# A decoder kernel: projections of four sequences at a time, and four lanes of two PSUM banks in place of two lanes of four

## The chip, the cores and the metric

The kernel runs on one core of a Trainium2 chip. The metric is the time of one execution on the device in microseconds (us). Five engines work side by side and meet in semaphores: PE (TensorE: matrix products, and transposes as products with an identity), DVE (VectorE), ACT (ScalarE), POOL (GpSimd) and SP, which here issues the DMAs. Each takes its instructions in the order in which they are written. PE writes to PSUM, which has eight banks of 512 fp32 columns for 128 partitions; DVE and ACT read it from there.

## The reference

Sixteen sequences of 128 tokens and 256 columns pass through six steps, each added to the running x after a layer norm:

```
x = x + attn0(ln(x))        # 32 heads of 64, window of 32 keys, rotary, a sink; softmax over 8 key heads' windows
x = x + xattn0(ln(x), ctx)  # 16 heads of 16, keys and values of ctx[b], rms norm of q and k
x = x + ffn0(ln(x))         # softmax over 64 experts' logits, best 8, weighted biases
x = x + attn1(ln(x))        # 32 heads of 8, softmax without mask, plus a memory term
x = x + xattn1(ln(x), ctx)  # products with a decay mask, SUMMED OVER ALL SEQUENCES in |.|: max(|sum|, 1)
x = x + ffn1(ln(x))         # 8 experts, the best 2 of each token, silu(gate) * up, down
```

The fifth step needs a sum over all sequences, so no sequence can enter it before all have left the fourth.

## The kernel before, in words

Three stages follow each other. The **first stage** takes each sequence through the first four steps and the products of the fifth; tokens lie on the partitions, 128 at a time. The **second** (`tensor_b`, `vector_b` and so on) finishes the fifth step, chooses the experts and scatters each token's row into a table in DRAM, sorted by expert. The **third** takes 39 blocks of 128 such rows through their expert and adds them to the output. Products that need fp32 accuracy are split: a number is a high half in fp16 plus a low half, and three fp16 products are added.

In the first stage two sequences run side by side in two *lanes*, u = 0 and 1. Lane u owns four PSUM banks, `ps{u}`, and one set of buffers (`big`, `ptf`, `qhl`, `xr`, ...). Eight *turns* of two sequences follow each other. What an engine does in a turn is cut into named pieces, and a table per engine (`TENSOR_TURN`, `VECTOR_TURN`, `SCALAR_TURN`, `POOL_TURN`) writes down the order of the two lanes' pieces; the table is the same in every turn.

A sequence's way through a turn begins with its *front*: layer norm of x (L1452, L1459 on `xin`), transposes of x and ctx on PE (L977, L978), the split of x's columns (L1472, L1476), keys, values and queries of attn0 as fp16 products (`keys`, `values`, `queries`; L948, tiles `wk`, `wv`, `wq`, with the bias as a product with `spread`), the rotary turn of q and k on DVE (L1486 to L1498 for k; L1516, L1517, L1527, L1528 for q), and their low halves (L1503, L1508, L1532). The keys, values and the two products of xattn1 of ctx come later in the turn (`of_context`, tiles `cT`, L1611, L1612, L1629, L1635).

Four softmaxes follow, one of attn0, one of xattn0, two (`3a`, `3b`) of attn1. Each has 2048 columns per lane, in two halves of two banks: scores on PE, maxima on DVE (L1542 or L1642), exponentials on ACT (L1301 or L1305), 16 transposes on PE (L1046), a high half on ACT (L1311), a low half on DVE (L1563), and the product with the values on PE (L944). With four banks both halves of the scores stand in PSUM together. The softmax of attn0 also divides by its sums on DVE (L1554 to L1557).

SP loads x and ctx of the next turn, keeps the normed columns for the second stage (`normed`), and at the start, behind the constants, clears the 19.5 MB table `scratch` with ten DMAs (L919).

Of the kernel before, what the change touches and what calls it, by code (L numbers as in the profile page):

```python
# [16 lines left out]
P = 128  # L29
# [45 lines left out]
MEMBER = {m: (f, k, len(ms)) for f, ms in FAMILIES.items() for k, m in enumerate(ms)}


def at(name, it, u):
# [5 lines left out]

TURNS = NSEQ // 2
TENSOR_TURN = """  # L90
1:T01 1:a50 0:tr1 1:a51 0:a7 1:a52 1:a53 0:pkk 1:a60 0:pk1 0:c10 0:c11 1:a61 0:T10 0:T11 1:kv1 0:pv1 0:pv1z
1:tr1 1:a7 0:atr 1:pkk 0:prj 1:pk1 1:c10 1:c11 0:tr2 0:a15 1:T10 0:a16 1:T11 0:a17 1:pv1 1:pv1z 0:tr3 1:atr
0:a19 1:prj 1:tr2 1:a15 0:pk3 1:a16 1:a17 0:memp 0:c3a0 1:tr3 0:c3a1 1:a19 0:T3a0 0:T3a1 1:pk3 0:pv3a 0:pv3az
0:c3b0 1:memp 0:c3b1 1:c3a0 1:c3a1 0:T3b0 0:T3b1 0:pv3b 0:pv3bz 1:T3a0 1:T3a1 0:tr4 0:mx1 0:mx2 1:pv3a 1:pv3az
1:c3b0 1:c3b1 0+a0 0+a1a 1:T3b0 0+a1b 1:T3b1 0+a1c 1:pv3b 1:pv3bz 0+a20 0+a21 1:tr4 1:mx1 1:mx2 0+a22 0+a23
1+a0 1+a1a 1+a1b 1+a1c 0+a3m 0+a30 0+a31 0+a32 0+a33 1+a20 1+a21 1+a22 1+a23 0+T00 0+T01 1+a3m 1+a30 1+a31
1+a32 1+a33 0+a50 0+a51 0+a52 0+a53 0+a60 0+a61 1+T00 0+kv1
"""
# [11 lines left out]
0:o0b 1:s01 0:o0d 1:n00 1:n01 0:a6v 1:l00 0:kvv 0:n1 0:kvp 0:xT1 1:l01 0:a7k 1:o0b 0:a7v 1:o0d 0:a8 0:a7q  # L110
0:s10 0:s11 1:a6v 0:l10 0:l11 1:kvv 1:n1 1:kvp 1:xT1 0:a11 1:a7k 1:a7v 0:a12 1:a8 1:a7q 0:a13 0:n2 1:s10 0:xT2
1:s11 0:a15v 0:a15t 0:a16v 1:l10 0:a17v 1:l11 0:n3 1:a11 0:xT3 1:a12 0:a19v 1:a13 0:a19e 1:n2 1:xT2 1:a15v
1:a15t 1:a16v 0:pk3v 1:a17v 0:mv 1:n3 1:xT3 0:s3a0 0:s3a1 1:a19v 1:a19e 0:l3a0 0:l3a1 1:pk3v 0:a22a 0:s3b0
1:mv 0:s3b1 1:s3a0 1:s3a1 0:l3b0 0:l3b1 0:a22b 0:n4 0:xT4 1:l3a0 1:l3a1 0:a32v 0+l0 1:a22a 0+n0 1:s3b0 0+a0v
1:s3b1 0+k0 1:l3b0 1:l3b1 1:a22b 0+v0 1:n4 0+k0l 1:xT4 0+q1 1:a32v 1+l0 1+n0 0+q2 1+a0v 0+q3
# [3 lines left out]
FIRST = {"l0", "n0", "a0v", "k0", "v0", "k0l", "q1", "q2", "q3", "q4", "ql0", "ql1", "a0", "a1a", "a1b", "a1c", "a20",  # L119
         "a21", "a22", "a23", "a3m", "a30", "a31", "a32", "a33", "T00", "T01", "a50", "a51", "a52", "a53"}  # L120


def all_turns(eng, own, order, stages, turn, later=None, before=()):

    order = [(int(item[0]), item[1] == "+", item[2:]) for item in order.split()]
    assert sorted((u, name) for u, _, name in order) == sorted((u, n) for u in (0, 1) for n in stages)
    turn[:] = [0, 0]
    for u, ahead, name in order:
        if ahead:
            if before and name == before[0]:  # L130
                before[1]()
                before = ()
            if later and name not in FIRST:
                later()
                later = None
            stages[name](u)
    if before:
        before[1]()
    if later:
        later()  # L140
    for it in range(TURNS - 1):
        for u, ahead, name in order:
            turn[u] = it + 1 if ahead else it
            stages[name](u)
    for u, ahead, name in order:
        if not ahead:
            turn[u] = TURNS - 1
            stages[name](u)


def program(nc, a, out):
    with ExitStack() as ctx:
# [15 lines left out]
        def two(name, shape, dt=F32):  # L168
            return [sb(f"{name}{u}", shape, dt) for u in range(2)]
# [1694 lines left out]
```

## Time and profile before

| | us |
|---|---|
| median of 3 runs (lowest, highest) | 1772.84 (1771.69, 1775.52) |
| span of the profiled execution | 1772.1 |
| until the first product of the front | 26.3 |
| a turn of two sequences, middle of the run | 173.9 |
| second stage | 136.7 |
| third stage | 199.3 |

The profiled execution has no time of its own beside its span, 1772.1 us from the first to the last instruction; what lies around it is the 0.7 us to the median. Stage borders are read from SP: turns from the loads of x, the second stage from the loads of `normed`, the third from the loads of table rows. "PEclk" is TensorE's granted clock as a share of 2.4 GHz; its levels are 1.0 and 0.5 (1.2 GHz), and what lies between is a mean over both. Busy shares are of the stretch named.

### The profile page before, as it was taken

Reading aid. Unit: us, or ns where it says so; the run is one execution under the profiler, and the core shown is the slowest. Engines: PE = TensorE matmul, PEld = TensorE weight load, DVE = VectorE, ACT = ScalarE, POOL = GpSimd, SP = SyncE. Lnnn points to the kernel's source line nnn. Section 1 sums busy time; section 2 is a strip of 40 time slices with the busy share of each in tenths; the row PEclk is TensorE's granted clock in tenths of the full one; section 3 lists DMA queues with packets and bytes.
Section 4 is the critical chain, followed back from the end, with each engine's and each line's share of the span. In section 5 each row is a group of like instructions: output and inputs, shape, how many; then the busy total and the mean of one; then the engine's idle time right before and its main releaser. Section 6 shows DMA issues by size and latency. Waiting matters only on the chain.

```text
span 1772.1 us, 35749 instructions
## 1 busy us (share of the span) xinstructions
PE 1328.7 (75%) x14566; PEld 1008.5 (57%) x14566; DVE 1261.0 (71%) x2529; ACT 656.5 (37%) x1533; POOL 213.0 (12%) x375
## 2 busy tenths in 40 slices
PE   3786778677867886788678768876876656549996
PEld 2574557465646664566457645765665544426664
DVE  5776787679767877787778777967896759643332
ACT  3233523343334333424342443234333433223442
POOL 1010001000100010001000100010001014533333
PEclk9796689678957786878688868876898669869998
DMA  9920000000000000000000000000000036223332
GB/s 315 334 68 1 5 17 2 0 13 8 2 1 19 3 1 1 19 2 1 1 19 2 1 1 19 2 1 1 8 2 1 4 139 209 85 69 59 58 61 40
DMA packets 51216, 70.48 MB, mean 40 GB/s; under 512 B 4912, under 2 KB 46576, under 8 KB 49520
## 3 DMA queue, kind: packets, MB, share of 16 engines
q1 hardware_dynamic: 43904, 58.83, 10.4%
q0 software_dynamic: 7152, 9.38, 3.2%
q8 instruction: 118, 1.93, 0.5%
q14 instruction: 42, 0.34, 0.1%
HBM read 34.52 MB, written 33.67 MB: 38 GB/s over the span
## 4 chain that ended last, share of the span: by engine, by line
PE 42%; DVE 38%; ACT 12%; issue 4%; DMA 2%; POOL 1%; SPq 0%; DVEq 0%; POOLq 0%
PE ps L944 21%; PE ps L948 12%; ACT big L1305 8%; PE ps L1046 5%; DVE ptf L1563 4%; DVE st L1642 3%; ACT ptf L1311 1%; DVE big L1557 1%; DVE ptf L1516 1%; DVE big L1517 1%; DVE st L1554 1%; DMA out<-ptf 1%; DVE xT L1581 1%; PE ps L969 1%; DVE bst L1452 1%
## 5 line engine op out<-in xcount | busy, mean ns | idle before, releaser
L1046 PE MATMUL ps<-ident,big 128*128 128x128 f32 x1024 | 197.7, 357 | 99.2 <-DVE big L1557 54.3
L1305 ACT ACTIVATE big<-ps,st 128x128 f32<-128x128 f32 x768 | 206.2, 402 | 135.1 <-DVE st L1644 135.1
L1046 PEld LDWEIGHTS ps<-ident,big 128*128 128x128 f32 x1024 | 161.0, 186 | 133.0 <-ACT big L1305 73.3
L1563 DVE TENSOR_TENSOR ptf<-ps,ptf 128x1024 f16<-128x1024 f32 x128 | 154.3, 1218 | 53.1 <-ACT ptf L1311 52.1
L1311 ACT ACTIVATE ptf<-ps 128x1024 f16<-128x1024 f32 x128 | 133.4, 1048 | 126.4 <-PE ps L1046 126.4
L1385 POOL TENSOR_TENSOR rstd<-mv,eps 128x1 f32<-128x1 f32 x80 | 17.5, 219 | 1213.7 <-DVE mv L1454 1213.7
L1642 DVE TENSOR_REDUCE st<-ps 128x8 f32<-128x1024 f32 x96 | 117.0, 1219 | 32.2 <-PE ps L944 31.7
L944 PE MATMUL ps<-wo,qhl 128*128 128x256 f32 x512 | 117.2, 385 | 0.6
L944 PEld LDWEIGHTS ps<-wo,qhl 128*128 128x128 f32 x512 | 95.7, 191 | 15.5 <-issue 1.9
L944 PE MATMUL ps<-experts,ptf 128*128 x312 | 100.8, 385 | 0.0
L948 PE MATMUL ps<-xT_h,wq_h 128*128 128x128 f16 x512 | 95.8, 228 | 0.0
L948 PE MATMUL ps<-xT_l,wq_h 128*128 128x128 f16 x512 | 95.1, 227 | 0.7 <-issue 0.7
L948 PE MATMUL ps<-xT_h,wq_l 128*128 128x128 f16 x512 | 95.3, 227 | 0.3 <-issue 0.3
L771 DVE TENSOR_TENSOR vall<-vall,ps 128x512 f32<-128x512 f32 x39 | 26.9, 688 | 89.4 <-ACT vall L569 89.4
L824 POOL DMA_INDIRECT out<-ptf x39 | 60.5, 1552 | 135.4 <-ACT ptf L581 120.1
L1386 POOL TENSOR_TENSOR rstd<-rstd,eps 128x1 f32<-128x1 f32 x112 | 64.7, 578 | 8.8
L948 PEld LDWEIGHTS ps<-k_h,qhl 32*128 32x128 f16 x2048 | 57.1, 101 | 13.0 <-issue 9.9
L969 PE MATMUL ps<-ident,xn 128*128 128x128 f32 x128 | 36.1, 375 | 37.2 <-DVE xn L1459 37.2
L948 PE MATMUL ps<-spread,b 64*128 64x512 f16 x80 | 34.1, 426 | 39.8 <-DVE qhl L1476 39.8
L948 PE MATMUL ps<-k_l,qhl 32*128 32x64 f16 x1024 | 58.9, 203 | 5.5 <-issue 5.5
L948 PEld LDWEIGHTS ps<-xT_h,wq_h 128*128 128x128 f16 x512 | 52.1, 102 | 16.6 <-issue 16.6
L948 PE MATMUL ps<-k_h,qhl 32*128 32x64 f16 x2048 | 59.8, 203 | 2.2 <-issue 2.2
(341 smaller groups left out, 3406.9 us busy)
## 6 DMA issues: line engine op xcount, KB each, us to landing
scratch<-blank SPq DMA_DIRECT2D x10, 1950.0 KB, 18.2
big<-in_gu SPq DMA_DIRECT2D x8, 1024.0 KB, 5.4
ptf<-scratch SPq DMA_DIRECT2D x39, 130.0 KB, 2.1
kf<-in_dn SPq DMA_DIRECT2D x8, 512.0 KB, 6.3
xin<-in_x SPq DMA_DIRECT2D x16, 128.0 KB, 2.1
cin<-in_ctx SPq DMA_DIRECT2D x16, 128.0 KB, 2.2
big<-in_wq SPq DMA_DIRECT2D x2, 1024.0 KB, 8.5
wo<-in_wo SPq DMA_DIRECT2D x1, 2048.0 KB, 13.7
```

What stands on the lines that cost most here:

```text
L771: tt(prod[j % 2], sil[j % 2], ps_up(j), ALU.mult).then_inc(sig("c_prod"), 1)
L824: pool.indirect_dma_start(out_rows, bass.IndirectOffsetOnAxis(ap=place, axis=0), row_out[j % 3], None, compute_op=ALU.add).then_inc(sig("l ...
L944: return pe.matmul(o, l, r, start=start, stop=stop)
L948: return pe.matmul(o, l, r, start=start, stop=False, skip_group_check=True)
L969: m = pe.transpose(ps_f(u, bank, P, k * P), src[u][:, k * P:(k + 1) * P], ident[:])
L1046: m = pe.transpose(ps_f(u, j // 4, P, (j % 4) * P), big[u][:, j * P:(j + 1) * P], ident[:])
L1305: m = f(big[u][:, c], ps_all[u][:, c], ACT.Exp, scale=scale, bias=st32[u][:, 3, j:j + 1])
L1311: f(pt_h[u][:, c], ps_all[u][:, c], ACT.Copy).then_inc(sig(f"pt{n}h{h}", u), 1)
L1386: pool.tensor_tensor(y, y, minus_half, ALU.pow).then_inc(sig(done, u), 1)
L1452: link(dve.bn_stats(bst[u][:], x))
L1563: S(u, tt(pt_l[u][:, c], ps_all[u][:, c], pt_h[u][:, c], ALU.subtract), f"pt{n}l{h}")
L1642: link(red(m_, p8, AX.X, ALU.max))
```

## The change

The first stage is cut in two: a *front* for all sequences, and a *middle* with the rest.

**Front.** Four groups of four sequences. The 2048 query and 512 key columns of a group are ten *pairs* of 2 x 128 weight columns (`f_pair`): the weights stand in PE, and 512 tokens (four sequences) move past them, 14 fp16 products of 512 columns per pair, into PSUM lane n % 2. DVE multiplies a pair by cos and by sin (`f_rotate`, 2 x 1024 columns), POOL adds and subtracts (`f_turn`, 2 x 512), ACT takes the high half (`f_high`, 1024), and DVE and POOL take the low half of one half each (`f_low`, 512). Values, keys and values of ctx, and the products of ctx with Wh are made for four sequences too, in PSUM lanes 2 and 3. All results go to DRAM (`q_kept`, `k_kept`, `v_kept`, `kT_kept`, `vp_kept`, `c_kept`), 34 MB in all. When all are stored (`front_done`), the middle begins.

**Middle.** Four lanes of two PSUM banks, four turns. A sequence's q, k, v, keys and values are loaded from DRAM. Each softmax is done a half at a time: the second half's scores wait for the first half's exponentials (or shifted scores), the second half's transposes for the first half's low half. POOL takes over the division in attn0's softmax (`normed0`, 2 x 1024 columns a sequence) and two additions to x of 256 columns; ACT takes over the copies of transposed columns and of attn0's output (L1581, L1568, L1662, L1695 before). Five tables (one for SP as well) list every piece of all four turns one by one. The clearing of `scratch` now stands behind the first loads of lane 3.

**Second stage.** Its x and its products of ctx come back from DRAM (`x_back`, `v_back`, 2 MB each). The rest is as before.

The tables' lines, and new code that the text speaks of (cut):

```diff
-VECTOR_TURN = """
-0:q4 1:k0 0:ql0 0:ql1 1:v0 1:k0l 0:s00 0:s01 0:n00 1:q1 1:q2 1:q3 0:n01 1:q4 1:ql0 1:ql1 0:l00 0:l01 1:s00
...
+VECTOR_ORDER = """
+0:s00 1:s00 2:s00 0:s01 0:l00 1:s01 0:l01 1:l00 0:t00 1:l01 2:s01 0:t01 1:t00 2:l00 2:l01 3:s00 1:t01 2:t00 0:a6 0:n1 2:t01
...
-        PS = [ctx.enter_context(nc.psum_tensor(f"ps{u}", [P, 4, 512], F32)) for u in range(2)]
+        PS = [ctx.enter_context(nc.psum_tensor(f"ps{u}", [P, 2, 512], F32)) for u in range(LANES)]
...
+            def f_pair(g, j):
...
+                if n >= 2:
+                    pe.wait_ge(sig("f_rot"), n - 1)
...
+                for a in range(2):
+                    o = PS[n % 2][:, a, :]
...
+                    mm(o, b0[:, cb + c:cb + c + P], ones[:], True, False)
+                    for k in range(KT_):
+                        m = mm3(o, w_h[:, k, c:c + P], w_l[:, k, c:c + P], fT_h[g % 2][:, k, :], fT_l[g % 2][:, k, :],
+                                False, k == KT_ - 1)
...
+            def f_turn(g, j):
...
+                pool.tensor_tensor(o[:, :, 0, :], t[:, 0, 0], t[:, 1, 1], ALU.subtract)
+                pool.tensor_tensor(o[:, :, 1, :], t[:, 0, 1], t[:, 1, 0], ALU.add).then_inc(sig("f_comb"), 1)
...
+            def f_rotate(g, j):
...
+                for i, table in enumerate((cosT, sinT)):
+                    m = tt(t[:, i].rearrange("p a s t -> p (a s) t"), p, table[:, None, :].to_broadcast([P, 8, T]), ALU.mult)
...
+            def load_c(u):
...
+                if seq(u) == LANES - 1:
+                    clear()
...
+            def load_kT(u):
+                sp.wait_ge(sig("pv0", u), at("pv0", turn[u], u))
+                move(kp[u], kT_kept[seq(u)], f"in{u}")
...
             def scores1(u, half):
...
                 if half == 0:
-                    W("qkT1", u)
                     W("qT1", u)
-                for j in range(8 * half, 8 * half + 8):
+                    pe.wait_ge(sig(f"in{u}"), 128 * (turn[u] + 1))
+                else:
+                    W("e10", u)
```

PE in the middle of a turn, before: xattn0 and attn1 of two lanes, `ps0` and `ps1`, where 16 transposes (L1046) of one lane stand in one piece and a lane's two halves of scores (`v_l<-v_h`, 8 each) close together.

```order
L1156 MATMUL ps1<-ident,lg1 64x128
L944 MATMUL ps1<-ebias,wt1 128x256
L944 MATMUL ps0<-mem,aT0 128x65 x4
L944 MATMUL ps0<-v_l0,v_h0 128x128 x8
L969 MATMUL ps1<-ident,xn1 128x128 x2
L944 MATMUL ps0<-v_l0,v_h0 128x128 x8
L944 MATMUL ps1<-wm,xT1 128x384 x2
L1046 MATMUL ps0<-ident,big0 128x128 x16
```

PE in the middle now, where `ps0` to `ps3` are four sequences, `vhl` holds the packed q and k of a lane, and L1236 are the transposes:

```order
L1236 MATMUL ps1<-ident,big1 128x128 x8
L1062 MATMUL ps0<-wx,xT0 128x256 x2
L1062 MATMUL ps2<-vp32,ptf2 128x9 x48
L1062 MATMUL ps3<-vhl3 128x128 x8
L1236 MATMUL ps1<-ident,big1 128x128 x8
L1273 MATMUL ps2<-ident,xn2 128x128 x2
L1285 MATMUL ps0<-identb,vhl0 128x128 x8
L1062 MATMUL ps3<-vhl3 128x128 x8
```

A lane's transposes come in eights, with three pieces of three other lanes between them, and so do its halves of scores.

DVE in the front part of a sequence before (turn and low halves of q stand among other work):

```order
L1516 TENSOR_TENSOR ptf0<-ps0,sinI 128x1024
L1517 TENSOR_TENSOR big0<-ps0,cosI 128x1024
L1472 TENSOR_TENSOR xT_l1<-ps1,xT_h1 128x2x128
L1476 COPY qhl1<-xT_h1 128x512
L1476 COPY qhl1<-xT_l1 128x512
L1527 TENSOR_TENSOR big0<-big0,ptf0 128x512
L1528 TENSOR_TENSOR big0<-big0,ptf0 128x512
```

DVE in the front now, one pair and the packing beside it (L1734 turns, L1740 is the low half, L1760 to L1765 pack ctx's keys):

```order
L1760 SCALAR_TENSOR_TENSOR kf0<-kf0,kr,rows 128x256 x2
L1764 CAST kpk<-kf0 128x32x32
L1765 TENSOR_TENSOR kpk<-kf0,kpk 128x32x32
L1709 BN_STATS fst<-xall 128x6 x4
L1712 BN_AGGR fmv<-fst 128x2 x4
L1734 TENSOR_TENSOR big0<-ps0,cosT 128x1024
L1734 TENSOR_TENSOR big0<-ps0,sinT 128x1024
L1740 TENSOR_TENSOR qst0<-ptf0,qst0 128x16x32
```

The subtraction and addition of L1527 and L1528 are gone from DVE; they are POOL's `f_turn`.

SP now, at the start of the middle (`vhl0<-kT_kept` are the keys of xattn0 for lane 0's first sequence):

```order
L930 DMA vp13<-vp_kept 128x544
L1050 DMA out_0<-blank 128x256
L1054 DMA scratch<-blank 128x15x260 x10
L930 DMA vhl0<-kT_kept 128x1024
L930 DMA xall<-q_kept 128x4096
```

The ten clearing DMAs stood behind the constants before and now stand ahead of the first keys of xattn0.

## Rows read from the trace of the kernel before

**Rows 1.** The page's first part: busy us, share of the span, instructions.
```profile
PE 1328.7 (75%) x14566; PEld 1008.5 (57%) x14566; DVE 1261.0 (71%) x2529; ACT 656.5 (37%) x1533; POOL 213.0 (12%) x375
```

**Rows 2.** Stretches: length, PE, PEld, DVE, ACT, POOL busy, PE clock, DMA share, GB/s.
```profile
34.80:87.00 52.20, 38.38 (x679) 30.77 (x677) 42.81 (x59) 11.30 (x16) 0.83 (x2) 0.80 1.07 331
569.20:743.10 173.90, 133.50 (x1633) 104.15 (x1633) 135.13 (x261) 66.57 (x162) 11.04 (x28) 0.78 0.02 6
604.00:613.00 9.00, 9.00 (x221) 8.07 (x221) 7.89 (x9) 1.97 (x2) 0.00 (x0) 0.50 0.02 5
1436.00:1572.70 136.70, 72.94 (x340) 55.71 (x340) 99.92 (x310) 39.61 (x68) 60.14 (x96) 0.79 0.45 155
1572.70:1772.00 199.30, 181.38 (x1170) 118.85 (x1170) 66.74 (x117) 73.23 (x157) 60.51 (x39) 0.95 0.33 53
```

**Rows 3.** DVE's groups in 569.2 to 743.1, by form: busy us, mean ns, idle.
```profile
L1557 DVE TENSOR_TENSOR big<-big,st 128x1024 f32<-128x1024 f32 x4 | 4.9, 1225 | 0.1
...
L1516 DVE TENSOR_TENSOR ptf<-ps,sinI 128x1024 f32<-128x1024 f32 x4 | 4.9, 1217 | 0.7 <-PE ps L948 0.7
...
L1581 DVE COPY xT<-ps 128x256 f32<-128x256 f32 x8 | 3.4, 422 | 2.5 <-PE ps L969 2.4
...
L1527 DVE TENSOR_TENSOR big<-big,ptf 128x512 f32<-128x512 f32 x4 | 2.7, 686 | 0.0
...
L1508 DVE TENSOR_TENSOR k_l<-kf,k_h 128x512 f16<-128x512 f32 x2 | 1.4, 686 | 0.0
...
L1695 DVE COPY wt<-ps 64x128 f32<-64x128 f32 x2 | 0.5, 273 | 0.0
...
L1689 DVE TENSOR_TENSOR sm<-sm 128x1 f32<-128x1 f32 x2 | 0.3, 160 | 0.1
```

**Rows 4.** The same stretch as Rows 2, of matmuls with tile wq_h, wk_h, wv_h, b in turn.
```profile
569.20:743.10 173.90, 12.11 (x128) 9.97 (x128) 0.00 (x0) 0.00 (x0) 0.78 0.02 6
...
569.20:743.10 173.90, 4.53 (x32) 3.43 (x32) 0.00 (x0) 0.00 (x0) 0.78 0.02 6
...
569.20:743.10 173.90, 5.70 (x16) 1.37 (x16) 0.00 (x0) 0.00 (x0) 0.78 0.02 6
...
569.20:743.10 173.90, 6.00 (x14) 1.32 (x14) 0.00 (x0) 0.00 (x0) 0.78 0.02 6
```

**Rows 5.** PE in order of time: start us, us, line, tiles, shapes, count.
```profile
26.26 0.29 PE L948 MATMUL ps<-xT_h,wk_h 128*128 128x128 f16 x1
...
32.36 0.60 PE L948 MATMUL ps<-wv_h,qhl 128*128 128x512 f16 x2
32.80 0.38 PE L948 MATMUL ps<-wv_l,qhl 128*128 128x512 f16 x1
```

**Rows 6.** POOL's and DVE's instructions of a line: ns lowest/median/highest.
```profile
L1386 POOL TENSOR_TENSOR rstd<-rstd,eps x112: 548/548/746, 19.0 to 1429.5; 128x1 f32<-128x1 f32 x112
...
L1385 POOL TENSOR_TENSOR rstd<-mv,eps x80: 189/191/279, 18.7 to 1429.2; 128x1 f32<-128x1 f32 x80
...
L1557 DVE TENSOR_TENSOR big<-big,st x32: 1224/1224/1226, 65.4 to 1315.0; 128x1024 f32<-128x1024 f32 x32
```

**Rows 7.** The chain of waits, one softmax of attn1: start us, us, what.
```profile
691.56 1.14 DVE st L1642
...
692.93 4.26 ACT big L1305 x16
...
697.23 1.79 PE ps L1046 x8
...
699.04 1.03 ACT ptf L1311
...
700.10 1.24 DVE ptf L1563
```

**Rows 8.** SP in order of time: start us, us of the issue.
```profile
34.79 51.76 SPq L919 DMA_DIRECT2D scratch<-blank  x10
87.02 6.35 SPq L932 DMA_DIRECT2D xin<-in_x  x1
```

More of the change, by code:

```diff
@@ L116 @@
-"""
[L119 to L148, printed above, removed]
+TENSOR_ORDER = """
@@ L151, in program, with in_order @@
+3:sn
+"""
+def in_order(order, stages, turn):
+    times = {}
+    for item in order.split():
+        u, name = int(item[0]), item[2:]
+        turn[u] = times.get((u, name), 0)
+        times[u, name] = turn[u] + 1
+        stages[name](u)
+    assert times == {(u, name): TURNS for u in range(LANES) for name in stages}, times
 def program(nc, a, out):
@@ new lines, in lane_buffers @@
+        def lane_buffers(make, lanes):
+            shapes = {"xr": [P, DM], "xn": [P, DM], "bst": [P, 6], "mv": [P, 2], "rstd": [P, 6], "xT": [P, KT_, T],
+                      "cT": [P, DM], "big": [P, 2048], "ptf": [P, 2048], "st32": [P, 4, 32], "af": [P, DM],
+                      "aT": [P, KT_, T], "sm": [P, 16]}
+            return {name: each(make, name, shape, F32, lanes) for name, shape in shapes.items()}
+        lane = lane_buffers(sb, range(2))
+        tri, route = sb("tri", [P, 2 * P], H16), sb("route", [P, 16 + NB + NE * NE])
@@ L936, in _, with rows_of_group @@
-            for u in range(2):
-                keep(u, TURNS - 1, slice(TURNS - 1, TURNS))
+            def rows_of_group(g):
+                b = g % 2
+                if g >= 2:
+                    sp.wait_ge(sig("f_ln"), g - 1)
+                    sp.wait_ge(sig("f_ct"), g - 1)
+                move(x4[b], A["x"][4 * g:4 * g + 4].rearrange("s p d -> p s d"), f"rows_in{b}")
+                move(c4[b], A["ctx"][4 * g:4 * g + 4].rearrange("s p d -> p s d"), f"rows_in{b}")
+            rows_of_group(0)
@@ new lines, in clear @@
+            def clear():
+                sp.dma_start(out[NSEQ], blank[:, 0:DM]).then_inc(sig("stored"), 16)
+                rows_of = scratch.rearrange("(c p) d -> p c d", p=P)
+                nothing = blank[:, None, :].to_broadcast([P, 15, RW])
+                for i in range(SLOTS // (15 * P)):
+                    sp.dma_start(rows_of[:, 15 * i:15 * i + 15, :], nothing).then_inc(sig("cleared"), 16)
+            in_order(SYNC_ORDER, {"kT": load_kT, "q": load_q, "x": load_x, "v": load_v, "c": load_c, "sx": store_x,
+                                  "sn": store_n}, turn)
@@ L1084, in a7 @@
+                S(u, m, name)
             def a7(u):
@@ new lines, in _ @@
+            for k in range(KT_):
+                m = f(wq_h[:, k, :], qst[k][:].rearrange("p l s a n -> p (l s a n)")[:, 0:4096].bitcast(F32), ACT.Copy)
+            m.then_inc(sig("act_began"), 1)
+            for g in range(GROUPS):
+                f_context(g)
+                f_high(g, 0)
+                f_values(g, 0)
+                f_high(g, 1)
+                f_high(g, 2)
+                f_high(g, 3)
+                f_squares(g)
+                f_values(g, 1)
+                f_high(g, 4)
+                f_columns(g)
+                f_high(g, 5)
+                f_products(g)
+                f_high(g, 6)
+                if g + 1 < GROUPS:
+                    f_rows(g + 1)
+                f_high(g, 7)
+                f_keys(g, 0)
+                f_high(g, 8)
+                f_keys(g, 1)
+                f_high(g, 9)
@@ L1366, in _ @@
+            in_order(SCALAR_ORDER, stages, turn)
             scalar_b(act, f)
@@ L1370, in _ @@
         def _(pool):
-            for n in range(2):
-                for b in (xT_h, xT_l, k_h, k_l):
-                    pool.memset(b[n][:], 0.0).then_inc(sig("zeros"), 1)
-            turn = [None, None]
-            own = Own(pool, "pool_own", PER["pool"])
+            own = Own(pool, "pool_own")
             link = own.link
@@ L1774, in _ @@
+            last_sum = []
+            in_order(VECTOR_ORDER, stages, turn)
+            own.wait()
+            for v, it in last_sum:
+                dve.wait_ge(sig("added", v), at("added", it, v))
             vector_b(dve, own)
```

1481 lines of the change are left out of this document (870 added, 611 removed), and 10 rows, old and new, of the table DONE.

## The prediction

> **What bounds the kernel now.** The page's first part comes first: PE is busy in 75% of the span and DVE in 71%, so no engine is full over the whole [rows 1]. Such a mean hides stages, so the busy times by stretch come next [rows 2]. In a turn of 173.9 us PE works 133.5 (77%) and DVE 135.1 (78%), PE at a mean clock of 0.78. Neither is full: two lanes wait for each other, and each time one engine works for both there is nothing for the other. In the third stage PE works 181.4 of 199.3 us (91%) at 0.95; that is what this PE reaches when nobody holds it up. Between 604 and 613 us it is busy 9.00 of 9.00 us, yet at 0.50: dense work alone does not give the high level here. Third, the groups of DVE and the tiles of PE in that turn say what leaves it [rows 3, 4]. Fourth, the chain of waits through one softmax shows its latency [rows 7], and SP's order shows what the start waits for [rows 8].
>
> The profiled span is 1772.1 us and the median 1772.84; the sum below is made on the span, with the 0.7 us added at its end.
>
> **What leaves the turn.** DVE, per turn of two sequences: L1516, and L1517 and L1532 that cost as much, 3 x 4.9; L1527 and its twin L1528, 2 x 2.7; so 20.1 us of turning q. L1557 goes to POOL, 4.9. L1581 goes to ACT, 3.4, and L1568, whose 4 copies of 512 columns I price as L1527, 2.7. With L1503 (2 of 1024 columns, 2.4) that is 33.5. Some twenty smaller groups of front and context, from L1508 (1.4) to L1695 (0.5), add 21.3. So 54.8 of 135.1 leave [rows 2, 3]; 80.3 stay, 40.2 us a sequence.
>
> PE: the tiles wq_h 12.1, wk_h 4.5, wv_h 5.7 and b 6.0 leave, 28.3 us [rows 4]; products of ctx and its transposes add an estimated 9. Of 133.5 us 96.5 stay, 48.3 a sequence at clock 0.78, or 37.7 if it were 1.0. ACT gets the copies and loses high halves; from 66.6 us a turn [rows 2] it stays near 33 a sequence, no bound. So PE is still the longest engine of the middle at the present clock, DVE close behind.
>
> **What the front adds.** DVE per group of four sequences: 20 rotations of 1024 columns at 1.217 [rows 3], 24.3; ten low halves of 512 at 0.69, 6.9; five of 1024 for x and ctx, 6.1; keys 6.6, values 2.8, norms 4.1 by like rows; 51 us. PE per group: 140 products in the pairs and 28 like them. Two products of 512 columns begin 0.44 us apart (32.36 to 32.80) [rows 5], 0.22 each: 168 of them are 37 us, with transposes and fp32 products 46; at the clock of the first turn (0.80 in [rows 2]) 57.
>
> No row shows POOL with 512 columns of arithmetic. Its smallest instructions are 191 ns (L1385) and 548 ns (L1386) for one column [rows 6], where DVE needs 160 (L1689). The low bound is DVE's own 0.69; scaling by 191/160 gives 0.82, by 548/160 gives 2.35. I take 0.82, since L1385 is the plain operation and L1386 the special one. Three a pair are 2.5 us beside DVE's 5.1; at the high end 7.0, and POOL would set the front. The Trainium skill (GPSIMD Engine Reference, section 3.1, Elementwise — side-by-side cycle accounting) has a two-input add on GpSimd at about twice VectorE's time; no run here shows it. By that an estimate from its figure would be 1.15 us, still below DVE's share of a pair, and the sum would be the same.
>
> How full can it run? Between the 78% of a turn and the 91% of the third stage [rows 2] I take 85%: 51/0.85 = 60 us a group, 240 for four. Storing 34 MB at the 331 GB/s of the start [rows 2] takes 103 us and hides beside that.
>
> **The middle.** With four lanes an engine that waits for one can work for three others, against that stands that halves of a softmax follow one another in two banks. I take the same 85% and a clock of 0.82, a little up since gaps shrink: 48.3 x 0.78 / 0.82 / 0.85 = 54.1 us a sequence, 865 for sixteen, a turn of 216 us. POOL's normalisation is on the path of attn0's softmax, 2 x 1.64 by the same scaling, in place of 2 x 1.22 [rows 3]; other lanes cover that.
>
> **Seams.** The first product starts at 26.3 as now [rows 5]. DVE has also to make low halves of wq, 5 us. Between front and middle the last stores land, all is counted, and q comes back: 15 (bounds 6 to 25, from the single 6.35 us of an issue behind the clears up to four such). Ten clears took 51.8 us of SP to issue, and the next small load took 6.35 [rows 8]. They now stand ahead of lane 0's keys of ctx. The loads of four lanes before them, some 11.8 MB at 331 GB/s, are 35 us, so the keys land about 93 us after the barrier, while PE wants them after some 65: about 25 lost, once (bounds 0 and 60, since other lanes' attn0 can cover, or the tables can stop all of them). Filling and draining four lanes costs 20. In the second stage 4 MB come back, 12 us at 331 GB/s, of which I leave 8 uncovered (bounds 0 and 12). The second and third stages themselves stay, 136.7 + 199.3 = 336 [rows 2].
>
> Sum: 26.3 + 5 + 240 + 15 + 865 + 45 + 8 + 336 + 0.7 = 1541, taken as 1540. All but the middle is 676, so the time is 676 plus four turns.
>
> **Rivals.**
> *The clock rises, DVE binds.* If gaps shrink so far that PE mostly runs at 1.0, it needs 37.7 us a sequence and DVE 40.2, with semaphores 42.2. At the third stage's 91%: 46.4 us, 742 for the middle, and the front at 91% is 224: 1402. For it: 0.95 in the third stage. Against it: 0.50 in the dense 9 us [rows 2]. The Trainium skill (TensorE: Matmul & The Clock Gate, section Why this matters for your kernels) advises to keep TensorE continuously busy, so that it gets the full clock; the stretch from 604 to 613 disagrees here, and with the rule the sum would be this rival's.
>
> *Four lanes wait as two did.* A lane with two banks has half as much in flight, so four lanes may be worth two. At 77% and clock 0.78, PE's 48.3 gives 62.7 us a sequence, 1004: 676 + 1004 = 1680. For it: total PSUM and total work in flight have not grown. Against it: pieces are finer, and no projection holds a lane's four banks.
>
> *POOL holds the front.* At 2.35 us an operation a pair takes 7.0, and if DVE's operations with two operands in SBUF stand still meanwhile, 7.6: 76 us a group, 304, +64. The normalisation, 2 x 4.7 us in place of 2 x 1.22, then delays the middle by some 3 a sequence, 48: 1541 + 64 + 48 = 1653. L1557, with two such operands, took 1224 to 1226 ns all 32 times [rows 6], but POOL had only single columns to do beside it, so the row decides nothing. The Trainium skill (SBUF — State Buffer, section SBUF: two separate sides) calls the port that VectorE and GpSimd share an exclusive lock; no run here shows it yet.
>
> *Slower: the halves go one at a time.* The tables fix the order on each engine, so one late piece stops the pieces of other lanes behind it. A softmax of attn1 with both halves in flight runs from 691.56 to about 702 (maxima 1.14, exponentials 4.26, transposes 1.79, high 1.03, low 1.24) [rows 7]. One half alone, step after step with the hops between, is an estimated 9.2 us. A turn has four lanes x four softmaxes x two halves, 32; were only one in flight, 294 us, and 676 + 4 x 294 = 1852. It is slower than now from a turn of 274 us ((1772.8 - 676) / 4), when fewer than about 1.1 halves are in flight on average beside the rest. For it: wait chains between halves that did not exist (second scores behind first exponentials). Against it: DVE, PE and ACT can each have another lane's half.
>
> **Numbers.** Forecast 0.52 (its own range 1450 to 1620), clock and DVE 0.15, waits as before 0.15, POOL 0.08, slower 0.10. The range of 8 in 10 reaches from just under the first rival to just above the second, 1390 to 1690, and leaves out the slow case and the tails. All cases but the last are faster by far more than 0.2%, which is about what a measurement of this kernel can tell from no change; a turn that by chance lands there gets 0.01. Faster 0.89, same 0.01, slower 0.10.
>
> **What would show it.** In the changed kernel the four groups should end near 272 us (26 + 5 + 240), with DVE at about 85% in them, PE below it, and POOL near half. A turn should take 216 us, with PE at 85% and a clock near 0.82. In the first turn PE should stand once before the xattn0 scores, released by a DMA on `vhl0`, for about 25 us. The second and third stages should read about 145 and 199. If POOL is the releaser of DVE or ACT in the front, and its 512-column groups read above 1.7 us (5.1/3), the third rival holds. If PE's clock is above 0.9 and DVE above 88% in the middle, it is the first; if PE idles a quarter of each turn behind ACT and DVE, the second; a turn above 274 us, the slow one. The forecast as a whole is wrong if the front takes over 300 us or a turn lies outside 194 to 236.

## The result, and the profile after

The changed kernel takes 1667.83 us (median of 4 runs, 1662.22 to 1669.84), the kernel before, run beside it, 1773.61. The ratio is 0.9394 with a 95% interval of 0.9375 to 0.9414: 6.1% faster. The forecast was 1540, so the gain was forecast at more than twice its size. The time lies inside the range of 8 in 10 (1390 to 1690) and above the forecast's own range (1450 to 1620).

The page's first part for the changed kernel answers to [rows 1]:

```profile
PE 1237.4 (74%) x12902; PEld 882.6 (53%) x12902; DVE 1085.6 (65%) x2066; ACT 700.0 (42%) x1604; POOL 446.6 (27%) x511
```

Its busy times by stretch answer to [rows 2]: length, then busy us (count) of PE, PE's weight loads, DVE, ACT and POOL, PE's clock, DMA share, GB/s.

```profile
26.00:302.00 276.00, 229.40 (x984) 96.41 (x983) 210.16 (x218) 81.21 (x100) 167.41 (x127) 0.93 0.37 124
302.00:333.40 31.40, 1.89 (x16) 1.62 (x16) 10.10 (x26) 4.92 (x6) 10.71 (x11) 0.50 0.71 241
333.40:552.90 219.50, 164.78 (x2154) 132.05 (x2154) 136.85 (x275) 89.45 (x224) 32.87 (x48) 0.70 0.58 173
552.90:762.80 209.90, 170.59 (x2472) 140.53 (x2473) 161.27 (x317) 117.37 (x303) 35.11 (x54) 0.81 0.18 54
762.80:965.10 202.30, 166.12 (x2500) 137.14 (x2497) 154.51 (x308) 109.67 (x282) 35.33 (x54) 0.84 0.19 56
965.10:1175.60 210.50, 161.47 (x2459) 132.34 (x2460) 158.45 (x315) 115.94 (x300) 32.85 (x49) 0.80 0.09 26
1175.60:1317.90 142.30, 86.07 (x800) 66.18 (x797) 74.34 (x162) 57.24 (x159) 7.46 (x19) 0.61 0.03 9
1318.30:1467.90 149.60, 73.20 (x348) 55.54 (x347) 101.42 (x312) 39.90 (x69) 60.09 (x96) 0.77 0.49 170
1467.90:1668.00 200.10, 181.28 (x1170) 118.73 (x1170) 66.70 (x117) 73.33 (x157) 60.72 (x39) 0.95 0.34 53
```

The stretches are the front (until PE's last pairs), the seam, four turns measured where lane 0 finishes a sequence, the rest after lane 0's last one, and the second and third stage. The reader is to see two things. The stretch behind the three turns in the middle, 142.3 us, has PE busy in only 60% at a clock of 0.61. And the three turns (209.9, 202.3, 210.5, mean 207.6) are not full turns: they hold 2477 products of PE in the mean, where a quarter of the middle's 10385 (2154 + 2472 + 2500 + 2459 + 800) is 2596. Lane 0 goes first in the tables, so its turns are the shortest of the four, and the other lanes fall behind it. At the same pace a full turn, all the work of four sequences, takes 207.6 x 2596 / 2477 = 218 us, by DVE's busy time instead of PE's products 225. The forecast had 216.

The sum of the forecast against the span of 1668.0, term by term, with a turn of 217.6:

| term | forecast | measured | difference |
|---|---|---|---|
| start and front, until PE's last pairs | 26.3 + 5 + 240 = 271 | 302 | +31 |
| seam to the first product of the middle | 15 | 31 | +16 |
| four turns | 865 | 4 x 217.6 = 870 | +5 |
| ends of the middle (fill, drain, keys) | 45 | 984.5 - 870 = 114 | +69 |
| second stage | 145 | 150 | +5 |
| third stage | 199 | 200 | +1 |

With a turn of 225, the ends are 85 and the four turns 900; then they are 40 and 35 over. Either way the ends are the largest miss. By products, the 800 behind lane 0's last sequence are worth 67 us at the turns' pace and took 142.3, so the drain loses 75; the 2154 ahead of its first exit are worth 180 and took 219.5, so the fill loses 39, half of it in two waits of PE for the first loads of lanes 1 and 2 (14.3 and 5.0 us). SP's stores of x, one for each sequence as it leaves the middle, show lane 3's first three and then the last one of each lane (start us, us of the issue):

```profile
648.17 0.33 SPq L930 DMA_DIRECT2D x_kept<-xr  x1
...
896.60 0.33 SPq L930 DMA_DIRECT2D x_kept<-xr  x1
...
1119.53 0.33 SPq L930 DMA_DIRECT2D x_kept<-xr  x1
...
1175.57 0.32 SPq L930 DMA_DIRECT2D x_kept<-xr  x1
...
1243.28 0.32 SPq L930 DMA_DIRECT2D x_kept<-xr  x1
...
1281.84 0.32 SPq L930 DMA_DIRECT2D x_kept<-xr  x1
...
1316.74 0.32 SPq L930 DMA_DIRECT2D x_kept<-xr  x1
```

Lane 0 is ahead of lane 3 by 95 us at the first exit (552.9, 648.2), by 154 at the third (965.1, 1119.5) and by 141 at the last. In the turns before, the next sequence of lane 0 fills such time; behind the last turn there is none, and the second stage needs all sixteen.

At the keys of ctx nothing was lost. SP issued the ten clears from 367.5 to 420.9 and lane 0's keys behind them, as foreseen. Yet PE came to the first scores of the cross attention (435.53, `vhl,ptf`) straight from a projection of another lane, with no idle time shown ahead of either (start us, us):

```profile
428.50 7.10 PE L1062 MATMUL ps<-wo,vall 128*128 128x256 f32 x32
435.53 0.62 PE L1062 MATMUL ps<-vhl,ptf 64*128 64x128 f16 x8
```

### The profile page after: what moved, and what is told of

Same layout as the page of the kernel before. It is cut to its first block, busy times and chain, and to the rows that moved or that the text cites. A ratio compares the mean times of both kernels' runs of the same rounds, so it can differ in the third digit from the quotient of the medians.

```text
span 1668.0 us, 32434 instructions
## 1 busy us (share of the span) xinstructions
PE 1237.4 (74%) x12902; PEld 882.6 (53%) x12902; DVE 1085.6 (65%) x2066; ACT 700.0 (42%) x1604; POOL 446.6 (27%) x511
## 4 chain that ended last, share of the span: by engine, by line
PE 44%; DVE 30%; issue 6%; ACT 6%; DMA 5%; POOL 5%; SPq 2%; POOLq 0%; DVEq 0%
PE ps L1062 31%; PE ps L1236 6%; DVE ptf L1887 5%; PE ps L1065 4%; DVE st L1925 4%; DMA out<-ptf 3%; ACT big L1534 3%; SPq L930 2%; POOL ptf L1633 1%; POOL ptf L1634 1%; DVE st L1870 1%; ACT ptf L1540 1%; DVE big L1873 1%; DVE vhl L1900 1%; POOL qst L1639 1%
## 5 line engine op out<-in xcount | busy, mean ns | idle before, releaser
L1236 PE MATMUL ps<-ident,big 128*128 128x128 f32 x1024 | 185.2, 343 | 45.7 <-DVE ptf L1887 31.7
L1236 PEld LDWEIGHTS ps<-ident,big 128*128 128x128 f32 x1024 | 154.5, 179 | 65.8 <-DVE ptf L1887 31.0
L1887 DVE TENSOR_TENSOR ptf<-ps,ptf 128x1024 f16<-128x1024 f32 x128 | 154.2, 1214 | 49.7 <-ACT ptf L1540 49.6
L1633 POOL TENSOR_TENSOR ptf<-big 128x512 f32<-128x512 f32 x40 | 63.2, 1581 | 127.5 <-DVE big L1734 127.5
L1443 ACT ACTIVATE qst<-ptf 128x1024 f16<-128x1024 f32 x32 | 33.8, 1057 | 136.5 <-POOL ptf L1634 136.5
L1691 POOL TENSOR_TENSOR big<-big,st 128x1024 f32<-128x1024 f32 x32 | 61.0, 1906 | 108.3 <-DVE st L1882 108.3
L1062 PE MATMUL ps<-vp,ptf 128*128 128x9 f16 (+1 forms) x2304 | 67.0, 170 | 30.0 <-DVE ptf L1887 29.7
L1062 PEld LDWEIGHTS ps<-vp,ptf 128*128 128x128 f16 x2304 | 64.2, 99 | 39.5 <-DVE ptf L1887 36.8
L1734 DVE TENSOR_TENSOR big<-ps,cosT 128x1024 f32<-128x1024 f32 x40 | 48.7, 1217 | 31.3 <-PE ps L1062 25.9
L1870 DVE TENSOR_REDUCE st<-ps 128x16 f32<-128x1024 f32 x32 | 38.9, 1216 | 44.9 <-PE ps L1065 44.8
L1062 PE MATMUL ps<-experts,xlow 128*128 x156 | 59.9, 384 | 0.0
L1062 PE MATMUL ps<-wo,xall 128*128 128x256 f32 x256 | 58.8, 389 | 0.4 <-ACT xall L1545 0.4
L1062 PE MATMUL ps<-experts,vall 128*128 x468 | 57.5, 273 | 1.1 <-ACT ptf L625 1.1
```

The lines of the kernel that those rows point to most:

```text
L1062: return pe.matmul(o, l, r, start=start, stop=stop)
L1236: m = pe.transpose(ps_f(u, j // 4, P, (j % 4) * P), big[u][:, c], ident[:])
L1633: pool.tensor_tensor(o[:, :, 0, :], t[:, 0, 0], t[:, 1, 1], ALU.subtract)
L1691: S(u, pool.tensor_tensor(b16, b16, l_[:, :, None].to_broadcast([P, 16, 64]), ALU.mult), f"n0{h}")
L1734: m = tt(t[:, i].rearrange("p a s t -> p (a s) t"), p, table[:, None, :].to_broadcast([P, 8, T]), ALU.mult)
L1870: link(red(m_, p16, AX.X, ALU.max))
```

## The experiments

Each was timed against the kernel before on the same chip. The comparison of one with another goes by these ratios; the changed kernel's own is 0.9394 (0.9375 to 0.9414). Differences in us are between the medians.

**The border between two groups.** PE waits 10.1 us at each of the three borders of the front for the norm of the next group. Here the norm's parts stand earlier.

```diff
 POOL, front:
+                    if j == 6 and g + 1 < GROUPS:
+                        f_root(g + 1)
                     f_turn(g, j)
...
 DVE, front:
+                f_stats(g + 1)
                 f_pack_keys(g, 0)
-                f_stats(g + 1)
                 f_rotate(g, 6)
                 f_low(g, 5)
+                f_norm(g + 1)
                 f_pack_values(g, 1)
-                f_norm(g + 1)
 PE, front:
                 f_pair(g, 7)
-                f_rows(g + 1)
                 f_pair(g, 8)
+                f_rows(g + 1)
```

> Front's group border: norms of the next group one step earlier on DVE and POOL (the roots ahead of pair 6's turn, the stats ahead of the packing of keys, the norm ahead of the packing of values), PE's transposes of x behind pair 8 in place of pair 7. Theory A (PE stands 10.1 us at each of three borders for the norm, L1720, and that is most of the front's excess): each stop falls to 3 us or less, the front ends 15 to 25 us earlier (327 to 302-312), time 1643 to 1653. Rival B (DVE and POOL, slowed by each other, bound the front; PE's stop is only where the slack gathers): the stop moves to other products, the front ends within 5 us of 327, time 1663 to 1668.

Measured: 1664.5 us, ratio 0.9380 (0.9352 to 0.9409), no difference that the intervals show. PE's waits in the front (us in total, times, longest), of the changed kernel and of this one:

```profile
PE ps L1083 <- DVE ptf L1720: 30.3, 3, 10.1
PE ps L1062 <- DVE fT_l L1725: 12.2, 1, 12.2
...
PE ps L1156 <- DVE kpk L1765: 2.7, 1, 2.7
PE ps L1062 <- DVE big L1734: 2.6, 2, 1.5
```

```profile
PE ps L1062 <- DVE fT_l L1725: 19.9, 4, 12.3
PE ps L1156 <- DVE kpk L1765: 10.9, 4, 2.7
PE ps L1062 <- DVE big L1734: 10.6, 8, 1.5
...
PE ps L1083 <- DVE ptf L1720: 3.4, 3, 1.1
```

The border's wait went from 30.3 to 3.4 us, and the three others grew from 17.5 to 41.4. The front ended 3.7 us earlier (first load of the middle at 323.5 in place of 327.2), not 15 to 25. Theory A falls: PE's stop was where the slack gathered, not its cause.

**The front without POOL.** DVE does the turns and both low halves.

```diff
 DVE, in f_rotate:
                 m.then_inc(sig("f_rot"), 1)
+                f_turn(g, j)
 DVE, in f_low:
                 tt(*[f_half(x, 0) for x in (...)], ALU.subtract).then_inc(sig("f_lo_v"), 1)
+                tt(*[f_half(x, 1) for x in (...)], ALU.subtract).then_inc(sig("f_lo_p"), 1)
 POOL, front:
-                    f_turn(g, j)
-                    f_low(g, j - 1)
```

> All of POOL's elementwise work of the front (turns, half of the low halves) is done by DVE. If POOL and DVE hold each other up, DVE's own operations beside POOL become short (L1760 from 1488 to about 484 ns, L1773 of 512 columns from 1165 to about 690), so DVE has some 64 us a group (53.5 - 9 + 20.6) and the front stays within 15 us of now. If they do not, these stay long, DVE has 74 us a group or more and the front is 30 to 60 us longer, time 1700 to 1730.

Measured: 1654.07 us, ratio 0.9328 (0.9301 to 0.9356). With POOL's work taken back, the kernel is 14 us faster. DVE's groups of the changed kernel in one group of four sequences (126 to 196), then the same four of this kernel (busy us, mean ns | idle before):

```profile
L1760 DVE SCALAR_TENSOR_TENSOR kf<-kf,kr,rows 128x256 f32<-128x256 f32 x4 | 5.8, 1488 | 0.0
...
L1764 DVE CAST kpk<-kf 128x1024 f16<-128x1024 f32 x2 | 3.1, 1536 | 0.1
L1772 DVE CAST vpst<-kf 128x512 f16<-128x512 f32 x2 | 2.6, 1277 | 0.0
...
L1773 DVE TENSOR_TENSOR vpst<-kf,vpst 128x512 f16<-128x512 f32 x2 | 2.3, 1165 | 0.1
```

```profile
L1752 DVE SCALAR_TENSOR_TENSOR kf<-kf,kr,rows 128x256 f32<-128x256 f32 x4 | 1.8, 480 | 0.0
...
L1765 DVE TENSOR_TENSOR vpst<-kf,vpst 128x512 f16<-128x512 f32 x2 | 1.4, 695 | 0.1
L1756 DVE CAST kpk<-kf 128x1024 f16<-128x1024 f32 x2 | 1.4, 694 | 0.1
...
L1764 DVE CAST vpst<-kf 128x512 f16<-128x512 f32 x2 | 0.8, 422 | 0.0
```

The same instructions are 1.7 to 3.1 times as long beside POOL: 1488 against 480 ns, 1277 against 422, 1536 against 694, 1165 against 695, together 8.4 us of a group (4 x 1.01, 2 x 0.84, 2 x 0.86, 2 x 0.47). Rotations, which read PSUM, keep 1214 to 1217 in both. What is lengthened is what begins while POOL has an operation of 512 columns running (start us, us):

```profile
154.09 1.64 POOL L1633 TENSOR_TENSOR ptf<-big 128x512 f32<-128x512 f32 x1 [5.86 <-DVE big L1734]
...
154.53 1.49 DVE L1772 CAST vpst<-kf 128x512 f16<-128x512 f32 x1
```

The cast begins inside POOL's operation and ends 0.3 us behind it. L1765, with both operands in SBUF, begins at 148.8, while POOL stands idle from 148.2 to 154.1, and has 1226 ns in both kernels. The stretch of one group in the changed kernel and here:

```profile
126.86:196.00 69.14, 57.60 (x254) 24.69 (x253) 54.13 (x59) 21.64 (x26) 44.62 (x34) 0.93 0.43 145
```

```profile
123.80:189.50 65.70, 57.94 (x253) 24.70 (x252) 63.91 (x90) 21.93 (x26) 2.41 (x4) 0.95 0.45 153
```

DVE alone is busy 97% of 65.7 us; shared with POOL, it is busy 78% of 69.1. How much of what the sharing costs is the hold-up and how much the handing over from DVE to POOL and back was not separated. The Trainium skill (SBUF — State Buffer, section SBUF: two separate sides) calls the port of VectorE and GpSimd an exclusive lock, held against DVE instructions with two inputs in SBUF or in a mode that uses both of its ports; the four groups above, 1.7 to 3.1 times as long beside POOL, agree.

**The clears first.** They are issued at the start of the front.

```diff
+            sp.wait_ge(sig("later"), 16 * 19)
+            clear()
             for g in range(GROUPS):
...
             def load_c(u):
-                if seq(u) == LANES - 1:
-                    clear()
```

> The ten clears are issued at the start of the front in place of ahead of the first keys of the cross attention. The prediction's term (25 us lost to those keys behind the clears, bounds 0 and 60): time 1643. Rival (other lanes' work covers it: the trace shows no wait of PE for these keys): time within 4 us of 1668, the first lane's first sequence ends at 553 less at most 3.

Measured: 1660.5 us, ratio 0.9357 (0.9329 to 0.9386): some 7 us, with intervals that overlap. Lane 0's first sequence leaves at 546.8 in place of 552.9 us, the last sequence at 1314.1 in place of 1316.7. PE comes to the first scores of the cross attention as it did, 7.0 us behind the start of the projection and with no wait, so the 25 us of the forecast are not there. A gain of a few us is not settled. What does go are 4.4 us in which PE waited for nothing that the profile shows (`issue`, between 302 and 560 us; here 0.2); why is open.

**The division back on DVE.** `normed0` stands behind `l00` and `l01` in DVE's table, and its two names go from POOL's list of marks to DVE's.

```diff
 VECTOR_ORDER, its first line:
-0:s00 1:s00 2:s00 0:s01 0:l00 1:s01 0:l01 1:l00 0:t00 ...
+0:s00 1:s00 2:s00 0:s01 0:l00 0:n00 1:s01 0:l01 0:n01 1:l00 1:n00 0:t00 ...
```

> The division in attn0's softmax goes back from POOL (1906 ns each, 32 of them) to DVE (about 1225). If DVE binds the middle, 32 x 1.225 = 39 us more of DVE make the time 20 to 40 us longer. If latency or the hold-up between POOL and DVE binds it (as it did in the front), 0 to 15 us less. If neither, within 5 us of 1668.

Measured: 1688.46 us, ratio 0.9519 (0.9486 to 0.9552), 20.6 us slower than the changed kernel. Its turns are 215.8, 209.5 and 219.9 us long against 209.9, 202.3 and 210.5, 7.5 us each. So moving this piece to POOL paid, 7.5 of the 4 x 2 x 1.225 = 9.8 us that DVE saves in a turn, while moving the front's pieces cost. In the third of these turns the clock was 0.74 in place of 0.80, so a part of its 9.4 us may be the clock's. POOL's time for the piece in the changed kernel:

```profile
L1691 POOL TENSOR_TENSOR big<-big,st 128x1024 f32<-128x1024 f32 x32 | 61.0, 1906 | 108.3 <-DVE st L1882 108.3
```

**The last turn alone.** The pieces of the first three turns keep their order among themselves; in the fourth the sequence with most left goes first, the youngest. The end of PE's table:

```diff
 TENSOR_ORDER, its last two full lines:
-2:pk3 3:pv1 1:T4a 2:mem 3:atr 3:prj 2:S3a 1:T4b 1:pv4 2:S3b 3:tr2 3:rl 1:tr4 2:T3a 1:mx1 3:rwT 1:mx2 3:eb 2:T3b 2:pv3 3:tr3
-2:S4a 3:qkv3 2:S4b 3:pk3 2:T4a 3:mem 3:S3a 2:T4b 2:pv4 3:S3b 2:tr4 3:T3a 2:mx1 2:mx2 3:T3b 3:pv3 3:S4a 3:S4b 3:T4a 3:T4b
+1:T3a 3:tr2 2:S3b 3:rl 0:S4b 1:T3b 3:rwT 2:T3a 3:eb 1:pv3 0:T4a 1:S4a 2:T3b 3:tr3 3:qkv3 2:pv3 1:S4b 0:T4b 2:S4a 3:pk3
+1:T4a 0:pv4 2:S4b 3:mem 3:S3a 2:T4a 1:T4b 3:S3b 0:tr4 2:T4b 0:mx1 1:pv4 2:pv4 3:T3a 0:mx2 1:tr4 1:mx1 3:T3b 2:tr4 1:mx2
```

Lanes 0 and 1 now stand among the last pieces, where before there was lane 3 with lane 2.

> The five tables are those of the changed kernel except for the fourth turn, where the sequence that has most left goes first on every engine (the youngest, lane 3), so that the four lanes end together. Theory C (the forecast's 20 us for filling and draining was the failed step: after lane 0's last sequence the others need 142 us with PE busy 57%): the last sequences leave near 1290 in place of 1317 and close together, time 20 to 35 us less, 1633 to 1648. Rival D (what is left at the end is each lane's own latency, or the lower clock there, whatever the order): within 8 us of 1668.

Measured: 1639.51 us, ratio 0.9233 (0.9202 to 0.9263), 28 us faster. The last four sequences leave here at (SP, start us):

```profile
1244.06 0.32 SPq L933 DMA_DIRECT2D x_kept<-xr  x1
...
1255.71 0.32 SPq L933 DMA_DIRECT2D x_kept<-xr  x1
...
1257.23 0.43 SPq L933 DMA_DIRECT2D x_kept<-xr  x1
...
1286.69 0.32 SPq L933 DMA_DIRECT2D x_kept<-xr  x1
```

They now leave within 43 us in place of 141, for the same pieces of the same engines. So the order in the last turn alone is worth 28 us; rival D falls. How much of it the rule gives and how much the better fit of the new lines was not separated.

**All tables anew.** The pieces and each lane's own order stay; which lane goes first was searched for with each piece's median duration from the trace of the changed kernel.

```diff
 TENSOR_ORDER, its first line, cut:
-0:S0a 1:S0a 2:S0a 0:S0b 1:S0b 3:S0a 2:S0b 0:T00 0:T01 1:T00 0:W0a 1:T01 0:W0b 2:T00 0:P0 ...
+1:S0a 1:S0b 2:S0a 0:S0a 1:T00 2:S0b 1:T01 3:S0a 0:S0b 1:W0a 1:W0b 2:T00 1:P0 0:T00 2:T01 ...
 and its last one:
-3:pv4 3:tr4 3:mx1 3:mx2
+3:mx1 3:mx2 0:tr4 2:tr4 0:mx1 2:mx1 0:mx2 2:mx2
```

> All five tables written anew for the same pieces, from the durations of the profile of the changed kernel, so that the first and last turn are full too. If the order at the ends is what costs (theory C), the middle of 990 us is 70 to 100 us shorter, time 1570 to 1600. If steady work of PE and DVE bounds it (740 us of either in the middle), or the order is a detail, less than 30 us: 1640 or more.

Measured: 1603.43 us, ratio 0.9039 (0.9009 to 0.9069), 64 us faster than the changed kernel. Its stretches from the first product of the middle to the first sequence that leaves, the three turns behind it, and from the first that leaves in the last turn to the end of the middle:

```profile
335.40:539.20 203.80, 157.31 (x2182) 127.74 (x2183) 142.04 (x291) 92.97 (x234) 33.52 (x50) 0.78 0.62 186
539.20:768.90 229.70, 195.31 (x2617) 159.27 (x2616) 173.56 (x347) 126.06 (x326) 35.86 (x56) 0.75 0.17 52
768.90:981.90 213.00, 170.59 (x2531) 141.12 (x2530) 158.25 (x307) 113.89 (x298) 34.76 (x52) 0.84 0.18 54
981.90:1233.40 251.50, 208.25 (x2848) 169.00 (x2845) 198.54 (x408) 145.78 (x388) 37.46 (x60) 0.76 0.07 21
...
1233.40:1252.30 18.90, 16.03 (x206) 14.41 (x207) 13.34 (x26) 7.92 (x19) 2.29 (x6) 0.68 0.14 48
```

The stretch behind the first sequence to finish in the last turn is 18.9 us in place of 142.3, and the middle 1252.3 - 335.4 = 917 in place of 984.5. By the count of products, a full turn takes 694.2 x 2596 / 7996 = 225 us here, four of them 902, and the ends 917 - 902 = 15, where they were 114; by DVE's busy time 19, where they were 85. So the gain lies at the ends, and the pace of a full turn, 225 against 218 to 225, is no better. How much of the 64 us the last turn's order alone would give in these tables was not separated; the run before had 28 with other lines.

**Early loads.** q and k of lanes 0 and 1 are loaded while the last group is still in the front.

```diff
                         move(c_kept[4 * g:4 * g + 4]..., cst, "f_c_st")
+                        if g == GROUPS - 1:
...
+                            for u in range(2):
+                                move(qhl[u].bitcast(H16), q_kept[u]..., f"q_in{u}")
+                            sp.wait_ge(sig("f_kp"), 2 * GROUPS)
+                            sp.wait_ge(sig("f_vpk"), 2 * GROUPS)
...
```

> q and k of lanes 0 and 1 for the first turn are loaded while the last group's stores still wait, in place of behind the barrier. PE stands 33.7 us between the last product of the front (299.7) and the first of the middle (333.4), and 14.3 more for lane 1's k. If these loads end the waits: first product about 328.5, the gap before lane 1 gone, time 5 to 19 us less (1649 to 1663). If the later waits (lane 2's loads, values behind the barrier) take their place: within 4 us of 1668.

Measured: 1658.55 us, ratio 0.9346 (0.9306 to 0.9387), 9 us, with intervals that overlap. PE's first pieces of the middle (start us, us, ..., idle before and its releaser), in the changed kernel and here:

```profile
333.45 1.01 PE L1065 MATMUL ps<-mask,identm 128*128 128x256 bf16 x4 [28.71 <-DMA kf<-k_kept]
351.57 1.04 PE L1065 MATMUL ps<-mask,identm 128*128 128x256 bf16 x4 [14.34 <-DMA kf<-k_kept]
```

```profile
329.27 1.01 PE L1078 MATMUL ps<-mask,identm 128*128 128x256 bf16 x4 [23.79 <-POOLq L1671]
...
332.99 1.03 PE L1078 MATMUL ps<-mask,identm 128*128 128x256 bf16 x4
```

The middle starts 4 us earlier and lane 1 follows at 333.0 in place of 351.6. Of the 23.8 us left, 10 are the front's last pairs on DVE, ACT and POOL, whose last low half ends at 315.6; then POOL waits 12.3 us at the barrier, while the last stores are issued (until 321.8) and land.

**Together.** The front on DVE, the clears first, the early loads, and tables fitted to that start; then the same with the tables of the run for the slower start.

> Four edits together: the front's turns and low halves on DVE alone, the clears first, q and k of two lanes loaded early, and tables written anew for that start. If each edit acts on its own stretch (front, seam, start of the middle, its ends), the gains add: 1667.8 - 13.8 - 7.3 - 9.3 - 64.4 = 1573, and 1560 to 1580 with the tables fitted to the new start. If the early loads and the clears only fed a wait that the tables remove as well, 1580 to 1600.

> The same with the tables of the run before (made for the slower start). If what those tables gained lies at the ends of the middle, within 10 us of the kernel with the fitted ones; if the order must fit the start to the microsecond, 15 us or more slower than that one.

Measured: 1555.97 us, ratio 0.8767 (0.8732 to 0.8801), and 1583.87 us, ratio 0.8934 (0.8899 to 0.8969). The first beats both kernels, the changed one by 112 us. It is 17 us under the sum of the single gains; the second is 11 above it, though the two differ in the order of lanes alone. So the gains of front, seam and ends add, to within what a fitted order is worth: 28 us between the two, the expectation's case of 15 us or more. Nearly all of it lies at the start of the middle: the first sequence leaves at 499.2 us with the fitted tables and at 524.5 with the old ones, 25 us later, though their first products begin within 0.6 us (315.9 and 316.4); from the first sequence that leaves to the last both take 704 to 706. The better kernel's front, and its three turns between first exits:

```profile
26.00:291.00 265.00, 232.03 (x984) 96.95 (x983) 245.26 (x331) 82.56 (x100) 8.47 (x14) 0.94 0.63 207
...
499.20:721.50 222.30, 182.41 (x2570) 150.38 (x2570) 167.35 (x334) 120.99 (x313) 36.24 (x56) 0.79 0.18 51
721.50:940.90 219.40, 183.54 (x2672) 148.63 (x2670) 177.72 (x350) 124.89 (x326) 35.24 (x54) 0.83 0.18 52
940.90:1190.20 249.30, 201.59 (x2848) 166.15 (x2848) 193.99 (x390) 147.09 (x396) 36.59 (x58) 0.78 0.08 23
```

## Why the prediction was right in sign and wrong in size

**What came as forecast.** The mechanism of the gain held: four sequences take a front of 69 us and a full turn of 218 where two turns of 173.9 were needed, 61 us less, 244 for all sixteen. Of that the seam (31), the ends (114, where the kernel before had 18.5) and the loads of the second stage (13) take 139, which leaves 105, about the measured gain of 106. The sign rests on this.

**The failed step is "Filling and draining four lanes costs 20".** With the keys' 25 the ends were put at 45; they measure 114 (85 by DVE's busy time), with nothing lost at the keys. The prediction gives no reason for its 20; it is close to the 18.5 us that the two lanes of the kernel before lose (1436.0 - 26.3 - 8 x 173.9), and the prediction did not ask how far apart four lanes run. By the tables the older goes first, so lane 3 trails lane 0 by 141 us at the end, and in that stretch PE is busy 60% and DVE 52%. Shown by the last-turn run (28 us back by order alone) and by the new tables (the stretch from 142 to 19 us, the ends from 114 to 15, 64 us back). In the best kernel almost nothing of it is left: its middle is 1206 - 316 = 890 us, and four full turns at its own pace are 887 (691.0 us for 8090 products, 222 for 2596; by DVE's busy time 881). What could still go is the turns' own, and is open.

The miss had no sign of its own among those that the prediction set: a turn of 208 or 218 lies inside 194 to 236, and the front stayed under 300 us.

**The keys behind the clears.** The mechanism named (keys late by 25 us) did not bind: at 435.5 PE had not waited for them. The bounds 0 and 60 hold the few us that the run with the clears first shows.

**The turn.** 216 forecast, 218 (to 225) measured for a full one, partly by luck, for two errors cancel. At the forecast clock of 0.82 PE works 80% of it, 174 us, where 48.3 x 4 x 0.78 / 0.82 = 184 and 85% were forecast, so the work that leaves was sized too small. (133.5 less the 28.3 and the 9 is 96.2, 48.1 a sequence, and not the 96.5 and 48.3 of the prediction; for a turn that is 1 us.) DVE works 171 (685.4 in the middle, a quarter), where 161 was forecast. That DVE is close behind PE held: 9.8 us of DVE more made a turn 7.5 longer.

**The front.** 245 forecast with the 5 for the low halves of wq, 276 measured, four groups of 69.1 in place of 60. PE's 46 at full clock are 57.6 at 0.93, or 53.6 by clock. 168 products of 512 columns at the forecast 0.22 are 37 of it, so transposes, fp32 products and what the bias products take beyond 0.22 are nearer to 17 than to the 9 in the forecast. That 57 us of PE was forecast, at 0.80, and 57.6 came is luck. DVE's 51 is 54.1, of which 8.4 is time held up by POOL and 45.7 its own. The cover was the larger miss: 78% in place of 85%. The run on DVE alone shows 97%, so the sharing with POOL kept DVE waiting, by hold-up or by handing over. POOL's operation of 512 columns takes 1156 to 1585 ns, inside the bounds 0.69 and 2.35 and 1.4 to 1.9 times the 0.82 taken:

```profile
L1633 POOL TENSOR_TENSOR ptf<-big 128x512 f32<-128x512 f32 x10 | 15.9, 1585 | 24.3 <-DVE big L1734 24.3
...
L1639 POOL TENSOR_TENSOR kst<-ptf,kst 128x512 f16<-128x512 f32 x3 | 3.5, 1156 | 0.0
```

The Trainium skill (GPSIMD Engine Reference, section 3.1, Elementwise — side-by-side cycle accounting) has twice VectorE's time; with 685 ns for DVE's own low halves, 1156 to 1585 are 1.7 to 2.3 times that, and agree. Twice DVE's 0.69 of this case would have been 1.38, not the 1.15 of the prediction's estimate; the mean of the 31 operations in the group is 1.41. "POOL near half" was 65% of a group (44.6 of 69.1).

**The seam.** 15 forecast, 31 measured from PE's last pairs, above the bound of 25. But 13 of the 31 are still the front, its last pairs on DVE, ACT and POOL (302 to 314.8, the end of POOL's last low half). What the term names, the last stores (12 us to the first load, at 327.2) and the first loads (6 us), came one after the other and took 18.6, inside the bounds. The front by that border misses by 44 in place of 31.

**The rivals.** *POOL holds the front* had the right mechanism at a lower price: DVE does stand still beside POOL, for 8.4 us of a group and not 16. ACT waits for POOL in the front (136.5 us in all, ahead of its high halves), as its sign asked; its other sign, above 1.7 us for 512 columns, did not come. *Four lanes wait as two did* gave 1680, close to the result, yet by a turn of 251 us that did not come, so by chance. *The clock rises* did not come: 0.80 to 0.84 in the turns. *Slower* asked for a turn above 274.

## What to carry to other kernels

Lanes that run one behind the other leave the engines less full at both ends, wherever a later stage needs all of them: read the stretch ahead of the first lane's first exit and the one behind its last by themselves, and in the last round let the lane with most left go first. A round timed at the lane that goes first is not a full round: count the work in it, here 2477 products of 2596. Work moved to an idle engine is only free if the engine it left can go on beside it: compare the durations of that engine's other instructions with and without the neighbour. A wait that stands out on one engine may only be where slack gathers; here 27 us of such waits were taken out, and 24 came back elsewhere.

## What the hardware showed that was not expected

An instruction of DVE with 256 columns went from 480 to 1488 ns beside POOL, a cast of 512 columns from 422 to 1277, and both engines pay: POOL's operation of 512 columns took 1.27 us where DVE read PSUM beside it (183.41, 184.64) and 1.64 where a low half of DVE on SBUF had begun 0.16 us ahead (154.09). POOL's product of 1024 columns with a broadcast factor took 1906 ns, where DVE needs 1225 [rows 3]. And TensorE's granted clock differed by stage, as a mean over its levels 1.0 and 0.5: 0.93 in the front with PE busy 83%, 0.82 in the turns with 80%, 0.61 in the drain with 60%. Whether the drain would be shorter at the turns' clock no run here shows.
